# A normalised adjacency product on one core: far tiles of six row blocks read by rows and summed on ScalarE

## The edit

The row-major matrix `adj` becomes one more input of the kernel. For row blocks 6 to 11 the far part of a row block is read by rows, in parts of up to 128 x 2048 elements, and each part is summed along its rows by one ScalarE activation with an accumulated output; VectorE adds the few partial sums into the degree. The far tiles of row blocks 6 to 11 are 6, 6, 5, 4, 3 and 2 tiles, read as 8, 8, 8, 4, 4 and 4 parts, with the same bytes as before. Products are split from step 6 on, and from step 9 on for column block 1 too. The reserve for dynamic DMA descriptors is set to 256 bytes, and the places for tiles go from 13 to 15. `LEAD = 2` names a constant that was written out before.

```diff
--- before.py
+++ after.py
@@ -3,7 +3,8 @@
 from contextlib import ExitStack
 
 
-def normalized_adjacency_layernorm(nc, adj_t, x, x_t, weight, bias, parked, out):
+def normalized_adjacency_layernorm(nc, adj_t, adj, x, x_t, weight, bias, parked, out):
+
 
 
 
@@ -28,18 +29,21 @@
     F32_MAX = 3.4028234e38
 
     BANKS = 7
-    OWN = 13
+    OWN = 15
     HI = 3
     HEAD, MID = 1, 6
-    SPLIT_FROM = 8
-    PLAIN = 2
+    SPLIT_FROM = 6
+    PLAIN = [2,2,2,2,2,2,2,2,2,1,1,1,1,1,1,1,1]
     AHEAD, AHEAD_SECOND = 1, 2
     ROWS = 4
     MORE_HI = 2
+    LEAD = 2
     CHAIN_AT = [0, 1, 2, 3, 4, 5]
     LOOK = [0,1,2,2,2,2,2,2,2,2,2,2,2,2,1,0]
     REACH = [3,3,3,3,3,3,3,2,2,2,2,2,2,2,1,0]
 
+    BY_ROWS = range(6,12)
+
 
 
     def waiting(i):
@@ -48,11 +52,19 @@
     def far(i):
         return [j for j in range(i, NT) if j - i > REACH[i]]
 
+    def by_rows(i):
+
+        return i in BY_ROWS and len(far(i)) > 0
+
+    def far_parts(i):
+
+        return [(k, a, min(CELLS, N - a)) for a in range(far(i)[0] * TILE, N, CELLS) for k in range(KB)]
+
     FIRST_DONE = min(i for i in range(NT) if not far(i))
     TURNS = NT + FIRST_DONE
 
     def row_of(turn):
-        return turn if turn < NT else turn - NT if turn < NT + 2 else TURNS + 1 - turn
+        return turn if turn < NT else turn - NT if turn < NT + LEAD else TURNS + LEAD - 1 - turn
 
     def waited_for(j):
         return [i for i in range(j + 1) if j in waiting(i)]
@@ -69,7 +81,7 @@
         return out + extra[put:]
 
     def summed(i):
-        return far(i)[::-1] + waiting(i)[::-1]
+        return ([] if by_rows(i) else far(i)[::-1]) + waiting(i)[::-1]
 
     def lower_step(row, col):
 
@@ -90,14 +102,15 @@
         rest = [item for item in lower if item not in head + mid]
         upper = []
         if i < NT:
-            upper = [("sum", i, j) for j in summed(i)]
+            upper = [("far", i, n) for n in range(len(far_parts(i)) if by_rows(i) else 0)]
+            upper += [("sum", i, j) for j in summed(i)]
         items = [("xw", i, 0)] if i < NT else []
         items += head + ([("save", i, 0)] if i < NT else [])
         if i == 0:
             return items + upper
         chain = [("fold", i - 1, 0), ("degrees", i - 1, 0), ("parts", i - 1, 0), ("guard", i - 1, 0),
                  ("scale", i - 1, 0)]
-        chain += [("factor", i - 1, 0)] if i >= SPLIT_FROM and i > PLAIN else []
+        chain += [("factor", i - 1, 0)] if i >= SPLIT_FROM and i > PLAIN[i] else []
         between = []
         for n, item in enumerate(mid):
             between += [c for c, at in zip(chain, CHAIN_AT) if at == n] + [item]
@@ -111,16 +124,18 @@
         after = [n for n, item in enumerate(body) if n > last_at and item[0] == "product"][:2]
         at = after[-1] + 1 if after else len(body)
         items += between + body[:at] + parks + body[at:]
-        if i == SPLIT_FROM - 1:
-            for j in range(PLAIN, i):
-                last = max(n for n, item in enumerate(items) if item[0] == "product" and item[2] == j)
+        if SPLIT_FROM - 1 <= i < NT:
+            for j in range(PLAIN[i + 1], i if i < SPLIT_FROM else min(i, PLAIN[i])):
+                uses = [n for n, item in enumerate(items) if item[0] == "product" and item[2] == j]
+                last = max(uses) if uses else len(items) // 2
                 items.insert(min(last + 3, len(items)), ("factor", j, 0))
         return items
 
     plan = [step(i) for i in range(NT + 1)]
     products = [(t, j) for s in plan for what, t, j in s if what == "product"]
     product_no = {p: n for n, p in enumerate(products)}
-    split = [(t, j) for s in plan[SPLIT_FROM:] for what, t, j in s if what == "product" and j >= PLAIN]
+    split = [(t, j) for i in range(SPLIT_FROM, NT + 1) for what, t, j in plan[i]
+             if what == "product" and j >= PLAIN[i]]
     split_no = {p: n for n, p in enumerate(split)}
     first_ahead = product_no[split[0]]
     first_second = min(product_no[t, j] for what, t, j in plan[NT] if what == "product")
@@ -149,6 +164,8 @@
     plain_through = {j: max((product_no[p] + 1 for p in products if p[1] == j and p not in split_no), default=0)
                      for j in range(NT)}
 
+    far_no = {(i, c): n for n, (i, c) in enumerate([(i, c) for what, i, c in order if what == "far"])}
+
 
     adds_before, n = [], 0
     for i in range(NT):
@@ -188,7 +205,9 @@
     loads, slot_of, load_count = [], {}, {}
     uses, free_at, free_after, lent_to = [0] * SLOTS, [-1] * SLOTS, [None] * SLOTS, {}
     for n, (what, t, j) in enumerate(order):
-        if what == "sum" and j in far(t):
+        if what == "far":
+            key, until, after = ("far", t, j), n, ("far", far_no[t, j] + 1)
+        elif what == "sum" and j in far(t):
             key, until, after = (t, j), n + 1, ("sum", added_by(t, j))
         elif what == "sum" or (what == "fetch" and (t >= NT or j < t)):
             key, until, after = (t, j), place["product", t, j], ("product", product_no[t, j] + 1)
@@ -268,6 +287,7 @@
         ones = sb("ones", [P, KB])
         minus_half = sb("minus_half", [P, KB])
         zeros = sb("zeros", [P, KB])
+        far_sum = sb("far_sum", [P, 3, KB])
         degree = sb("degree", [P, KB])
         is_inf = sb("is_inf", [P, KB], mybir.dt.int32)
         w_mean = sb("w_mean", [P, 1])
@@ -313,6 +333,8 @@
         w_ready = sem("w_ready")
         bias_summed = sem("bias_summed")
         added = sem("added")
+        far_summed = sem("far_summed")
+        far_joined = sem("far_joined")
         multiplied = sem("multiplied")
         hi_ready = sem("hi_ready")
         hi_multiplied = sem("hi_multiplied")
@@ -341,6 +363,7 @@
         y_ready = sem("y_ready")
 
         rows_of = x.rearrange("(t p k) c -> t p k c", k=KB, p=P)
+        adj_rows = adj.rearrange("(t p k) c -> t p k c", k=KB, p=P)
         out_rows = out.rearrange("(t p k) c -> t p k c", k=KB, p=P)
 
         def wait_loaded(eng, key):
@@ -368,11 +391,18 @@
                     what, count = after
                     if what == "product":
                         sp.wait_ge(multiplied, count)
+                    elif what == "sum":
+                        sp.wait_ge(added, count)
                     else:
-                        sp.wait_ge(added, count)
+                        sp.wait_ge(far_summed, count)
                 slot = slot_of[key]
-                sp.dma_start(tiles[slot][:, :].rearrange("p (k r) -> p k r", k=KB),
-                             adj_t[row_of(t), j]).then_inc(tile_loaded[slot], 16)
+                if key[0] == "far":
+                    k, a, width = far_parts(t)[j]
+                    sp.dma_start(tiles[slot][:, 0:width], adj_rows[t, :, k, a:a + width]
+                                 ).then_inc(tile_loaded[slot], 16)
+                else:
+                    sp.dma_start(tiles[slot][:, :].rearrange("p (k r) -> p k r", k=KB),
+                                 adj_t[row_of(t), j]).then_inc(tile_loaded[slot], 16)
 
         @block.vector
         def _(dve):
@@ -431,12 +461,25 @@
                     nc.vector.tensor_tensor(folded[0:1, :], folded[0:1, :], acc[i % BANKS][0:1, :], ALU.add
                                             ).then_inc(added, 1)
 
+            joined_before = [sum(len(far_parts(r)) // KB - 1 for r in range(i) if by_rows(r)) for i in range(NT)]
+
             def add_parts(i):
 
+                if by_rows(i):
+                    parts = len(far_parts(i))
+                    dve.wait_ge(far_summed, far_no[i, parts - 1] + 1)
+                    for c in range(1, parts // KB):
+                        nc.vector.tensor_tensor(far_sum[:, 0, :], far_sum[:, 0, :], far_sum[:, c, :], ALU.add
+                                                ).then_inc(far_joined, 1)
+                        dve.wait_ge(far_joined, joined_before[i] + c)
                 dve.wait_ge(degree_product, i + 1)
                 if i >= 1:
                     dve.wait_ge(powered, i)
-                nc.vector.tensor_copy(degree[:, :], degree_ps).then_inc(degree_ready, 1)
+                if by_rows(i):
+                    nc.vector.tensor_tensor(degree[:, :], degree_ps, far_sum[:, 0, :], ALU.add
+                                            ).then_inc(degree_ready, 1)
+                else:
+                    nc.vector.tensor_copy(degree[:, :], degree_ps).then_inc(degree_ready, 1)
 
             def guard(i):
 
@@ -596,6 +639,15 @@
                     act.wait_ge(multiplied, lent_to[HI_SLOTS[hi_of[n]]])
                 nc.scalar.activation(tile_hi[hi_of[n]][:, :], tile(t, j), ACT.Copy).then_inc(hi_ready, 1)
 
+            def sum_far(i, c):
+
+                wait_loaded(act, ("far", i, c))
+                if c == 0 and far_no[i, c]:
+                    act.wait_ge(degree_ready, i)
+                k, a, width = far_parts(i)[c]
+                row = tiles[slot_of["far", i, c]][:, 0:width]
```

(12 more changed lines are left out.)

## What the kernel has to compute

```python
# x: 8192 x 128, adj: 8192 x 8192, weight: 128 x 128, bias: 128, all float32
deg = jnp.sum(adj, axis=1)
d = deg ** (-0.5)
d = jnp.where(jnp.isinf(d), 0.0, d)
adj_norm = d[:, None] * adj * d[None, :]
out = adj_norm @ (x @ weight) + bias
y = x + out
result = (y - mean(y)) / jnp.sqrt(var(y) + 1e-5)      # mean and variance over the 128 columns
```

## Baseline

| | before |
|---|---|
| device time, median of 3 (lowest to highest) | 955.18 us (954.85 to 956.12) |
| profiled execution's own time / its span | 956.24 us / 954.4 us |
| moved by DMA, mean rate | 376.69 MB, 395 GB/s |
| TensorE matmul busy | 825.5 us (86%) |
| VectorE busy | 772.3 us (81%) |
| ScalarE busy | 438.1 us (46%) |
| GpSimd busy | 76.4 us (8%) |
| mean granted TensorE clock | 0.96 |

### Its profile

One profiled execution on the slowest core, in us unless ns is written; L12 is line 12 of the kernel. 1 busy time (PEld: TensorE's weight loads), 2 busy tenths in 40 slices (PEclk: granted clock), 3 DMA queues, 4 the chain that ended last, 5 costly groups with the idle time before them and its releaser, 6 DMA issues. The chain is left out here.

```text
span 954.4 us, 8740 instructions
## 1 busy us (share of the span) xinstructions
PE 825.5 (86%) x3088; PEld 565.7 (59%) x3088; DVE 772.3 (81%) x623; ACT 438.1 (46%) x515; POOL 76.4 (8%) x38
## 2 busy tenths in 40 slices
PE   0035858797989999989899999999999999999995
PEld 0012323343434444758586878778888888888774
DVE  5987676665545356999989898989999999999995
ACT  0000000000000011737375656576769788888886
POOL 0000000000000000001010101010110112222222
PEclk9986979798989999999999999999999999999998
DMA  8999999999999999999999999999888999999971
GB/s 359 421 421 421 422 421 421 421 421 423 421 420 400 423 422 422 421 421 420 422 374 413 422 419 405 383 413 407 323 328 327 386 418 418 418 417 418 418 294 44
DMA packets 60090, 376.69 MB, mean 395 GB/s; under 512 B 6672, under 2 KB 7056, under 8 KB 16528
## 3 DMA queue, kind: packets, MB, share of 16 engines
q1 hardware_dynamic: 51408, 360.80, 91.9%
q10 hardware_dynamic: 8640, 15.34, 4.3%
HBM read 368.51 MB, written 7.60 MB: 394 GB/s over the span
## 5 line engine op out<-in xcount | busy, mean ns | idle before, releaser
L462 DVE TENSOR_TENSOR tile_lo<-tile,tile_hi 128x2048 fp32r<-128x2048 f32 x166 | 375.4, 2286 | 21.5 <-ACT tile_hi L597 21.0
L597 ACT ACTIVATE tile_hi<-tile 128x2048 fp32r<-128x2048 f32 x166 | 312.2, 1912 | 79.2 <-PE acc L758 43.9
L757 PE MATMUL acc<-tile_hi,factors 128*128 128x512 f32 x720 | 282.8, 393 | 0.0
L758 PE MATMUL acc<-tile_hi,factors 128*128 128x512 f32 x720 | 280.5, 390 | 0.0
L411 DVE TENSOR_TENSOR sums<-sums,tile 128x2048 f32<-128x2048 f32 x87 | 199.2, 2290 | 27.2 <-DMA tile<-adj_t 25.8
L762 PE MATMUL acc<-tile_lo,factors 128*128 128x512 f32 x664 | 179.0, 391 | 7.4 <-DVE tile_lo L462 7.3
L745 PE MATMUL acc<-tile,scaled 128*128 128x512 f32 x368 | 171.2, 618 | 15.2 <-DMA tile<-adj_t 15.2
L758 PEld LDWEIGHTS acc<-tile_hi,factors 128*128 128x128 f32 x720 | 135.3, 188 | 27.5
L757 PEld LDWEIGHTS acc<-tile_hi,factors 128*128 128x128 f32 x720 | 135.2, 188 | 27.6
L762 PEld LDWEIGHTS acc<-tile_lo,factors 128*128 128x128 f32 x664 | 123.8, 188 | 37.3 <-DVE tile_lo L462 11.8
L745 PEld LDWEIGHTS acc<-tile,scaled 128*128 128x128 f32 x368 | 71.2, 198 | 104.2 <-issue 83.6
(11 more groups left out here) (57 smaller groups left out, 410.2 us busy)
## 6 DMA issues: line engine op xcount, KB each, us to landing
tile<-adj_t SPq DMA_DIRECT2D x296, 1024.0 KB, 13.2
tile_by_factors<-adj_t SPq DMA_DIRECT2D x32, 1024.0 KB, 17.4
tile_by_hi<-adj_t SPq DMA_DIRECT2D x12, 1024.0 KB, 21.3
xt_in<-x_t SPq DMA_DIRECT2D x16, 256.0 KB, 15.3
xt_in<-parked ACTq DMA_DIRECT2D x13, 256.0 KB, 10.2
sums<-x ACTq DMA_DIRECT2D x8, 256.0 KB, 7.6
scaled<-x ACTq DMA_DIRECT2D x8, 256.0 KB, 7.7
out<-sums ACTq DMA_DIRECT2D x8, 256.0 KB, 7.9
```

The source lines that it names most:

```text
L462: nc.vector.tensor_tensor(tile_lo[slot_of[t, j]][:, :], tile(t, j), tile_hi[hi_of[n]][:, :].bitcast(f32), ALU.subtract).then_inc(lo_ready, 1)
L597: nc.scalar.activation(tile_hi[hi_of[n]][:, :], tile(t, j), ACT.Copy).then_inc(hi_ready, 1)
L757: nc.tensor.matmul(bank, lo, moving, start=(first and k == 0), stop=False, skip_group_check=again)
L758: mm = nc.tensor.matmul(bank, hi, moving, start=False, stop=False, skip_group_check=again)
```

## Measured

The edit saved 0.53% of the run time.

The change made the kernel faster by half a per cent: 950.17 us (949.7 to 950.53, 4 runs) against 955.38 us (954.85 to 956.12, 4 runs), a ratio of 0.9947 with a 95% interval of 0.9935 to 0.996. That is 5.2 us of the 12 that were forecast; it lies inside the range of 933 to 954 us, in its slow part. The profiled execution of the kernel before took 956.24 us, above its median, and that of the changed kernel 950.05 us, so in the traces the difference is larger: the spans differ by 6.1 us.

A forecast was written before the change was run, and what follows sets the result against it. Loads at about 420 GB/s and a late stretch of never-idle TensorE were taken to bound the kernel, the end set by TensorE's progress when that begins; 4 us of loads and 8 us of lag gave 955 - 12 = 943 us, range 933 to 954.

The forecast's parts named there:

- The first term: Up to row block 12: some 4 us of loads no longer held back by places.
- The second term: Up to row block 12: TensorE lags the loads by 8 us less, an estimate of three or four tiles.
- 26 newly split products: Products newly split, about 2.62 us each against 3.3 us plain, save some 18 us of TensorE.
- they only lengthen slack: Load queue: the two places more only lengthen the slack that the later loads already have.
- The strongest way to slower: Row reads 40% slower than packed tiles cost 26 us, half the gain lost: about 970 us; slower in all 0.15.
- 99 us more work: ScalarE gets 26 tiles of sums and 26 roundings at 1.91 us, 99 us.
- 18 to 34 us free per 40: ScalarE's free time per 40 us window, taken as room for the added sums and roundings.

## Afterwards

### Why the direction was right and the size was not

**What happened.** The main cause of the 5.2 us is that 14 tile sums (32 us) left VectorE in row blocks 8 to 11, in a kernel whose two added places let the loads keep up. Before, VectorE was busy for 170.08 of the 180 us from 380 to 560 us, after for 151.98, and ScalarE's roundings, with which every split product begins, came to wait for something else. The stretch before and after (busy time and instructions of PE, PEld, DVE, ACT, POOL, granted clock, DMA share, GB/s):

```profile
380.00:560.00 180.00, 168.69 (x717) 129.50 (x717) 170.08 (x97) 109.40 (x87) 9.99 (x4) 1.00 1.00 413
```
```profile
380.00:560.00 180.00, 172.18 (x735) 133.62 (x734) 151.98 (x91) 139.90 (x130) 11.98 (x4) 0.99 1.02 420
```

The waits of ScalarE's roundings and of TensorE's weight loads for a remainder in it (total us, times, longest), before and after:

```profile
ACT tile_hi L597 <- PE acc L758: 21.8, 22, 3.5
...
ACT tile_hi L597 <- DMA tile<-adj_t: 9.8, 8, 2.9
PEld acc L762 <- DVE tile_by_factors_lo L462: 8.3, 6, 1.8
PEld acc L762 <- DVE tile_lo L462: 7.2, 4, 1.8
```
```profile
ACT tile_hi L640 <- DMA tile<-adj_t: 24.2, 9, 6.4
...
PEld acc L816 <- DVE tile_lo L505: 7.8, 11, 1.8
...
ACT tile_hi L640 <- PE acc L812: 4.3, 3, 1.7
...
PEld acc L816 <- DVE tile_by_factors_lo L505: 0.3, 1, 0.3
```

Before, ScalarE waited 21.8 us for TensorE to free a rounding buffer and 9.8 us for the tile itself; after, 4.3 and 24.2 us. TensorE's waits for VectorE's remainders fell from 15.5 to 8.1 us. The work has moved up to the loads. Where the gain arises is plainest with 15 places and the splitting as before: with the row reads added, the steps of row blocks 6 and 7 took 90.9 us for 90.7, and those of row blocks 8 to 11 187.3 us for 193.4. Two pairs of runs give the price of the row reads with 15 places: splitting as before, 954.69 us without them and 949.37 us with them, 5.3 us; splitting earlier, 960.97 us and 950.17 us, 10.8 us.

**Why it is small.** The forecast was 943 us, from 4 us of loads no longer held back and 8 us of lag that TensorE would make up. The first term was about right. The loads' mean rate up to that point went from 415 to 418 GB/s, and the 234.50 MB moved by then would have taken 564.7 us at the old rate (234.95 MB in 565.8 us) instead of 561.3: 3.4 us. The second term is the step that failed: "8 us less lag of TensorE behind them (an estimate, three or four tiles)". It was a guess, made without reading how far the loads were ahead: the lead, the bytes landed less the bytes that the program needs by then. When row block 12 began it was 3.2 tiles before (232.27 MB less 228.9) and 2.7 after (231.80 less 228.9): half a tile, 1.1 us. The 8 us of the forecast would have been all of it. The two make the 4.5 us by which row block 12 started earlier; 1.4 us came after it, from two more split products, and 0.2 us at the end, so the spans differ by 6.1 us; the profiled execution of the kernel before was slower than its median, and by the medians it is 5.2. With only a quarter of each row part loaded, the steps of row blocks 6 to 11 went from 279.6 to 265.1 us and the kernel to 934.59 us, and TensorE's idle time in them from 17.2 to 6.4 us, so the loads hold the changed kernel there; ScalarE's sums were a quarter shorter in that run too, and how much of it is theirs was not separated. Before, by contrast, loads alone were worth nothing: with only the two places added they held 420 GB/s up to 580 us, and the kernel took 954.69 us.

**The cheaper products.** The forecast had 26 newly split products save some 18 us of TensorE, and counted on it as the means to follow the loads. TensorE's busy time fell by 10.9 us, but the products of steps 6 and 7 stood against loads that ran at 417 to 420 GB/s in both kernels, so most of it turned into waiting: over the steps of row blocks 6 to 11 it was busy for 9.4 us less (262.41 for 271.81) and idle for 4.9 us more (17.2 for 12.3); the two of steps 12 and 13, where TensorE is never idle, gave 0.7 us each. Without any of the new splitting the kernel took 949.37 us against 950.17 us. What the early splitting won in steps 6 and 7 (88.3 us against 90.9) it lost in steps 8 to 11: there the changed kernel took 191.3 us, the one without new splitting 187.3 us, and at the start of step 8 it had less lead to use up (0.8 tiles against 2.2). But by step 12 its lead had grown to 2.7 tiles, where the other's had fallen to 1.8, so in these steps the loads were not all that held it. VectorE was busier, 151.98 against 148.43 us of 180; how much that costs, and how much the lead, was not separated.

**The two places.** The forecast said of the places, 15 for 13, that they only lengthen slack. This is true without the row reads (954.69 us with the places alone, 954.95 us without) and wrong with them: the whole change with 13 places took 959.01 us, 8.8 us more, and the row reads alone with 13 places 956.61 us, 7.2 us more than with 15. Far parts take up to 8 places where the tiles took 6, and some hold half the data, and with 13 places in the whole change the loads fell from 420 GB/s to 403 (260 to 380 us) and 401 (380 to 560 us); between 260 and 430 us a 1 MB row part landed 10.6 us after its issue instead of 20.3 (medians), so fewer loads were under way to bridge a wait for a place. That 8 parts stand for 6 tiles was known with the change, and the forecast did not carry it to the queue of free places.

**The rival that did not come.** The strongest way to slower, in the forecast, was row reads 40% slower than packed tiles. In the windows from 260 to 560 us the changed kernel moved 420 GB/s with row parts of 8, 6, 4 and 2 KB pieces among the loads, so they cost nothing by their pattern. The Trainium skill, "DMA: Bandwidth & Descriptors", section "Latency and other measured facts", reports that copies between HBM tensors ran at 207 GB/s per direction with a pitch of 512 KiB between partitions, 164 at 2 MiB and 103 at 4 MiB, where 214 is the full rate. Here the pitch is 128 KiB, and no run shows a drop.

**ScalarE.** The forecast of 99 us more work met 97.2 us of busy time (438.1 to 535.3), in part by luck: the row sums took 51.4 us and the reading of their accumulators 6.8, and 26 more roundings of 1.91 us make 49.7, 108 us together, of which some overlap with their neighbours in time. The forecast gave ScalarE 18 to 34 us free per 40; in 420 to 460 us it had 12.3, and after the change it was busy for 34.83 of 40 us there. It had the room, but less than was forecast. The Trainium skill, "Perfetto Trace Analysis", section "Optimizing Scalar/DVE Operations", says that moving some work to ScalarE may make sense when VectorE is saturated. The trace agrees where VectorE was saturated, from 380 us on (170.08 of 180 us busy), given the two places: with them the row sums on ScalarE took 954.69 us to 949.37. The earlier splitting shows the other side: in a kernel with the two places and without the row reads it filled VectorE to 107.00 of 120 us, and the time rose from 954.69 to 960.97 us.

| tile places | sums of far tiles in row blocks 6 to 11 | splitting as before | splitting earlier |
|---|---|---|---|
| 13 | VectorE | 954.95 us | not run |
| 15 | VectorE | 954.69 us | 960.97 us |
| 13 | by rows, ScalarE | 956.61 us | 959.01 us |
| 15 | by rows, ScalarE | 949.37 us | 950.17 us |

The table has every combination that was timed. "Splitting earlier" holds both the early products of steps 6 and 7 and the later ones of column block 1. The last field is the full change, timed against 955.38 us in its own series.

### What to carry to other kernels

Before counting on an engine to catch up with its loads, read the lead: bytes landed by a marker of the program minus the bytes that it needs by then. Up to that marker it caps the gain beyond what the loads themselves can be sped up, whatever work is taken off the engines; here it was 3.2 tiles, and half a tile of it was had. Offloading one engine and giving it buffers were each worth nothing alone here and 5 us together, so price them as a pair, and count buffers by pieces, not by bytes. Work made cheaper in a stage that the loads bound was worth nothing, and where it filled the next engine (here the remainders on VectorE, without the row reads) it cost 6.3 us.

### What the runs showed of the hardware

An activation with an accumulated output leaves a second instruction in the trace, ACTIVATION_READ_ACCUMULATOR, of 0.19 us each, 6.8 us for 36; the forecast left it out. The activations themselves took 1.90 us for 2048 columns and 1.05 us for 1024, so the same bytes in smaller parts cost a little more. Reading rows 128 KiB apart in pieces of 2 to 8 KB ran, mixed with packed tiles, at the same 420 GB/s as packed tiles alone.
